# A transformer block kernel: parts of the layer norms of chunks 0 and 1 moved ahead into the stage before

## The chip, the cores and the metric

One Trainium2 chip, all 8 cores. Each core works alone on its 4096 of the 32768 tokens; there is no exchange between cores. The metric is the device time of the slowest core in microseconds. Engines are named as the profile names them: PE (TensorE), PEld (its weight loads), DVE (VectorE), ACT (ScalarE), POOL (GpSimd) and SP (SyncE, which issues the DMAs).

## The reference

```python
x = L0_attn_x                      # (4, 8192, 1024)
x = x + attn_ref(layernorm(x))     # differential attention over the heads of one token,
                                   # then an FFN 1024 -> 4096 -> 1024 with relu, both pre-norm
x = x + ffn_ref(layernorm(x))      # FFN 1024 -> 4096 -> 1024, inputs, weights and hidden
                                   # values rounded to 8-bit fixed point
...
def _layernorm(x, axis=-1, eps=1e-5):
    m = jnp.mean(x, axis=axis, keepdims=True)
    v = jnp.var(x, axis=axis, keepdims=True)
    return (x - m) / jnp.sqrt(v + eps)
```

Each layer norm needs, for every token (a partition of the chip), the sum of its 1024 values and the sum of their squares; then mean, variance and `exp(-0.5 * ln(v + eps))`; then one pass that subtracts the mean and multiplies.

## The kernel before

**Blocks, stages, chunks.** After a preparation that scales, rounds and stores the weights as five images `simg` in DRAM (128 x 32768 bf16 each), a core runs 8 blocks of 512 tokens. A block is 4 chunks of 128 tokens, kept in SBUF as `XS` (f32). Each block goes through five stages (`sidx` 0 to 4), all four chunks through one stage before the next: attention, first and second half of the relu FFN, first and second half of the quantised FFN. "Half" is 2048 of the 4096 hidden values. Every stage has its own weight image, loaded by one DMA into one of two buffers `WB` (L1035); the load waits until PE is done with the stage that used the buffer before, and it stands in SP's queue behind all DMAs that the stages before have issued.

**The front of a chunk.** `ln_stats` (L472) computes the statistics: a row sum on DVE (L473), a Square with accumulation on ACT (L474), five operations of one column on DVE (L476 to L480), Ln and Exp on ACT (L482, L483). With `compound=True` (attention, where two layer norms follow each other) there are more, ending with Exp L493. They pass through the small tiles `SM` and `SM2`. `attn_front` (L526) then writes the normalised chunk to `UB` or `UB2` (even and odd chunks) with one POOL pass (L544). `ffn_front` (L816) does it on DVE: one pass (L825), or for the quantised FFN four passes (L829 to L835). In the second half of an FFN it does nothing. The transposes of `UB` on PE and their copies by ACT (L506, L510) follow: `attn_fq` into `HT`, `ffn_front_T` into `HTB`.

**The order of work.** There is no scheduler: every engine runs its instructions in the order in which the Python code calls them. A wait on a semaphore stands in the engine's queue ahead of the instruction, and all behind it waits too; every DVE, ACT and POOL instruction also waits for its predecessor to be complete.

- The attention stage (`stage_attn_pipelined`, L780) runs the front of chunks 0 and 1 first. Then for each chunk k: evacuations and DVE transposes of chunk k+1, front of k+2, `attn_combine(k)` (PE, L658), `attn_in2(k)` (four ACT copies L669, a DVE transpose L674), scores, the second product (L686), the norm over heads (`attn_rms`: L705 to L739, with POOL's L722 beside DVE's L718), softmax of k+1, projections of k+2, output projection (`attn_fmwo`, L759), and `attn_conn(k)`: POOL's pass L772 and the addition L777 on DVE. For k = 3 there is no other chunk to work on in between.
- An FFN stage (`stage_ffn_pipelined`, L966) runs for each chunk cm: front of cm+1, first product in two parts (`ffn_w1h`, L871), evacuation of part 0 (`ffn_evach`: ACT L886, or in the quantised FFN ACT L893 and L895, then DVE L899), transposes (`ffn_hidTh`), evacuation of part 1, second product (`ffn_w2h`, L929), transposes, second product, and `ffn_residual`: DVE adds `PB` to `XS` (L946). The second relu stage reloads the chunk of x by DMA into `SQ` and adds it (L952). The last stage writes y and loads the next block's chunk into `XS`, both from SP's queue.
- The next stage begins in code with `ffn_front(0)` or `attn_front(0)`, behind the last `attn_conn(3)` or `ffn_residual(3)`.

Of the kernel before, what the change touches and what calls it, by code (L numbers as in the profile page):

```python
# [6 lines left out]
F32 = mybir.dt.float32  # L7
# [78 lines left out]
def build_program():  # L86
# [57 lines left out]
    SM = sb("sm", [128, 16], F32)  # L144
# [327 lines left out]
    def ln_stats(xap, compound):  # L472
        em.op("dve", lambda e: e.reduce_sum(SM[:, 0:1], xap.rearrange("p (a b) -> p a b", a=1), axis=AX.X), inc="sDVE")  # L473
        em.op("act", lambda e: e.activation(TRASH, xap, AF.Square, accum_out=SM2[:, 0:1]), inc="sACT")  # L474
        W("dve", "sACT", em.val("sACT"))
        em.op("dve", lambda e: e.tensor_scalar(SM[:, 0:1], SM[:, 0:1], 1.0 / 1024.0, None, ALU.mult), inc="sDVE")  # L476
        em.op("dve", lambda e: e.tensor_mul(SM2[:, 1:2], SM[:, 0:1], SM[:, 0:1]), inc="sDVE")
# [5 lines left out]
        em.op("act", lambda e: e.activation(SM[:, 1:2], SM2[:, 5:6], AF.Exp, scale=-0.5), inc="sACT")  # L483
        if compound:
# [8 lines left out]
            em.op("act", lambda e: e.activation(SM[:, 2:3], SM2[:, 10:11], AF.Exp, scale=-0.5), inc="sACT")  # L493
# [27 lines left out]
    def ubp(c):  # L521
        return UB if c % 2 == 0 else UB2
# [3 lines left out]
    def attn_front(c, xl):  # L526
        st = AST.setdefault(c, {})
# [5 lines left out]
        if c - 3 in AST and "applied_p" in AST[c - 3]:  # L533
            W("act", "sPOOL", AST[c - 3]["applied_p"])
            W("act", "sDVE", AST[c - 3]["applied_d"])
        if c - 2 in AST and "ht_pe" in AST[c - 2]:
            W("pool", "sPE", AST[c - 2]["ht_pe"])
        if c - 1 in AST and "ub" in AST[c - 1]:
            W("dve", "sPOOL", AST[c - 1]["ub"])
            W("act", "sPOOL", AST[c - 1]["ub"])  # L540
# [239 lines left out]
    def stage_attn_pipelined(wb, v_wload, xl, bnd):  # L780
        AST.clear()
        attn_front(0, xl)
# [8 lines left out]
        for k in range(NCH):  # L791
# [174 lines left out]
    def stage_ffn_pipelined(blk, wb, v_wload, half, quant, bnd, last_stage=False, xl_next=None):  # L966
        if half == 0:
            FST.clear()
        ffn_front(blk, 0, half, quant)
        W("pe", "sDVE", bnd["pc_dve"])  # L970
        ffn_front_T(0, half, ptt_free=bnd["pc_act"])
        for cm in range(NCH):
# [36 lines left out]
    for blk in range(NBLK):  # L1009
# [103 lines left out]
```

How the kernel before makes its waits and increments, by code:

```python
    def wait(self, eng, name, v):  # L64
        if v <= 0 or self.hwm[eng].get(name, 0) >= v:
            return
        self.hwm[eng][name] = v
        s = self.sems[name]
        self.ops[eng].append(lambda e, s=s, v=v: e.wait_ge(s, v))
# [1 line left out]
    def op(self, eng, fn, inc=None, by=1):  # L71
        if inc is None:
            self.ops[eng].append(fn)
            return None
        if eng in ("dve", "act", "pool"):
            self.wait(eng, inc, self.val(inc))
        v = self.inc(inc, by)
        s = self.sems[inc]
        self.ops[eng].append(lambda e, fn=fn, s=s, by=by: fn(e).then_inc(s, by))
        return v
# [5 lines left out]
def build_program():  # L86
# [955 lines left out]
                xln = {}  # L1042
                bnd = stage_ffn_pipelined(blk, par, (wsem, wl), sidx - 3, True, bnd,
                                          last_stage=last, xl_next=xln)
                if last:
                    xl = xln
            prev_pe_done[par] = em.val("sPE")
            gidx += 1
    finals = [("sXY%d" % c, em.val("sXY%d" % c)) for c in range(NCH)]
    for _s, _v in finals:
        em.ops["sp"].append(lambda e, _s=_s, _v=_v: e.wait_ge(em.sems[_s], _v))
    with nc.Block() as block:
        block.sync(lambda e: ([f(e) for f in em.ops["sp"]], None)[1])
```

## Time and profile before

| | us |
|---|---|
| median of 2 runs | 5568.31 (5564.37 to 5572.24) |
| the profiled execution, its own time | 5568.35 |
| its span on the slowest core (core 2) | 5566.7 |
| spans of the 8 cores | 5503.8 to 5566.7 |
| preparation, to the first block | about 598 |
| one block (1241 to 1862) | 621 |
| of it: attention stage (1246 to 1495) | 249 |
| the two relu stages | 168 |
| the two quantised stages | 199 |

In the block from 1241 to 1862 PE is busy for 399 of 621 us, DVE for 169, ACT for 162, POOL for 69, and PE's mean granted clock is 0.81 of full speed. The share differs by stage: in the attention stage PE is busy for 113 of 249 us at a clock of 0.64, in the second relu stage for 76 of 84 at 1.00. All times of the timeline are counted from the start of the span. A timeline row gives start, duration, engine, line, operation, tiles and, in brackets, how long the engine was idle before it and for whom. In this profile a matmul row with "x16" is a merged group of sixteen.

### The profile page before, as it was taken

How to read it: one execution, taken by the hardware profiler on the slowest of the kernel's cores; microseconds unless marked ns; L12 is line 12 of the kernel's file. 1: busy time of each engine (PE TensorE's matmuls, PEld its weight loads, DVE VectorE, ACT ScalarE, POOL GpSimd, SP SyncE). 2: the span in 40 equal slices, each digit the busy share in tenths (PEclk: the TensorE clock that was granted, in tenths of full speed). 3: DMA queues.
4: the chain of work that ended last, by engine and by line, in shares of the span. 5: the costliest groups of instructions: out<-in, count | busy, mean ns of one | idle time of the engine just before them, and what ended most of it. 6: DMA issues, size and time to landing. Idle time of an engine off the chain costs nothing.

```text
span 5566.7 us, 60264 instructions; the slowest of 8 cores (5503.8 to 5566.7 us)
## 1 busy us (share of the span) xinstructions
PE 3331.6 (60%) x22881; PEld 1490.6 (27%) x22881; DVE 1414.7 (25%) x1825; ACT 1502.8 (27%) x2167; POOL 620.4 (11%) x258
## 2 busy tenths in 40 slices
PE   4400246684586547675577547675578548665678
PEld 0000123232232223232233223223233223223233
DVE  0011152213412242213311242214311341214221
ACT  2234222232223222232223222232223222322223
POOL 4000031001200030002200030002100130002100
PEclk8755568896698768896798768887699769886799
DMA  6765701413103401322112301321121301330130
GB/s 168 241 196 174 233 1 61 136 39 114 61 23 117 148 1 61 136 68 84 61 46 99 144 1 65 132 99 54 61 83 69 137 7 62 129 151 1 61 136 16
DMA packets 45948, 511.46 MB, mean 92 GB/s; under 512 B 9177, under 2 KB 9178, under 8 KB 37854
## 3 DMA queue, kind: packets, MB, share of 16 engines
q1 hardware_dynamic: 44514, 505.50, 25.3%
q0 software_dynamic: 1152, 2.10, 0.3%
q8 instruction: 189, 3.10, 0.2%
q14 instruction: 93, 0.76, 0.1%
HBM read 453.05 MB, written 58.72 MB: 92 GB/s over the span
## 4 chain that ended last, share of the span: by engine, by line
PE 53%; DMA 14%; DVE 13%; ACT 12%; issue 6%; POOL 1%; SPq 0%; DVEq 0%; another core or an unknown queue 0%; ACTq 0%; POOLq 0%
PE pa L871 15%; PE pb L929 15%; DMA wb<-simg 7%; PE pa L568 5%; PE pc L506 3%; PE pc L686 3%; PE pc L759 3%; PE pa L622 3%; PE pa L517 3%; PE pb L575 2%; ACT t1q L510 2%; DMA qt<-q1t 2%; DVE xr L718 2%; ACT t1k L510 1%; DMA sq<-w1t 1%
## 5 line engine op out<-in xcount | busy, mean ns | idle before, releaser
L871 PE MATMUL pa<-wb,htb 128*128 128x512 bf16 x4096 | 957.9, 388 | 149.9 <-DMA wb<-simg 110.5
L871 PEld LDWEIGHTS pa<-wb,htb 128*128 128x128 bf16 x4096 | 390.0, 99 | 714.3 <-issue 309.6
L929 PE MATMUL pb<-wb,t1q 128*128 128x512 bf16 x2048 | 503.0, 402 | 81.3 <-ACT t1q L510 81.3
L929 PE MATMUL pb<-wb,t1k 128*128 128x512 bf16 x2048 | 465.4, 380 | 84.0 <-ACT t1k L510 84.0
L946 DVE TENSOR_TENSOR xs<-xs,pb 128x1024 f32<-128x1024 f32 x128 | 156.3, 1221 | 1384.6 <-PE pb L929 732.3
L544 POOL TENSOR_SCALAR ub<-xs,sm 128x1024 bf16<-128x1024 f32 x32 | 121.0, 3782 | 3329.3 <-ACT sm L493 3032.5
L568 PE MATMUL pa<-wb,ht 128*128 128x512 bf16 x1024 | 287.0, 450 | 175.6 <-DMA wb<-simg 164.8
L506 PE MATMUL pb<-idn,ub 128*128 128x128 bf16 x256 | 32.3, 305 | 575.4 <-POOL sm L546 431.7
L722 POOL TENSOR_TENSOR xr<-qt,factb 128x512 bf16<-128x512 bf16 x64 | 239.9, 3749 | 610.1 <-ACT factb L712 605.3
L929 PEld LDWEIGHTS pb<-wb,t1q 128*128 128x128 bf16 x2048 | 200.9, 102 | 343.8 <-issue 155.5
L929 PEld LDWEIGHTS pb<-wb,t1k 128*128 128x128 bf16 x2048 | 191.7, 98 | 316.6 <-issue 106.3
L899 DVE TENSOR_SCALAR htok<-sq 128x1024 bf16<-128x1024 f32 x128 | 88.8, 694 | 718.4 <-ACT sq L895 718.4
L893 ACT ACTIVATE qt<-pa 128x1024 f32<-128x1024 f32 x128 | 131.1, 1024 | 514.0 <-PE pa L517 491.6
L686 PE MATMUL pc<-htb,at2t 32*32 32x64 bf16 x4096 | 123.8, 281 | 219.4 <-DVE at2t L674 114.9
L510 ACT COPY t1q<-pc 128x512 bf16<-128x512 bf16 x256 | 150.1, 586 | 344.9 <-PE pc L506 333.8
L506 PE MATMUL pc<-idn,htok 128*128 128x128 bf16 x2048 | 160.1, 222 | 130.8 <-ACT htb L510 93.8
L510 ACT COPY t1k<-pc 128x512 bf16<-128x512 bf16 x256 | 150.1, 586 | 302.6 <-PE pc L506 291.3
L886 ACT ACTIVATE htok<-pa 128x1024 bf16<-128x1024 f32 x128 | 131.1, 1024 | 340.4 <-PE pa L517 332.9
L622 PE MATMUL pa<-htb 32*32 32x32 bf16 x4096 | 119.2, 219 | 165.4 <-DVE htb L605 164.1
L568 PEld LDWEIGHTS pa<-wb,ht 128*128 128x128 bf16 x1024 | 112.0, 112 | 343.4 <-issue 265.3
L718 DVE TENSOR_TENSOR xr<-qt,factb 128x512 bf16<-128x512 bf16 x64 | 188.2, 2940 | 31.6 <-ACT factb L712 28.3
L474 ACT ACTIVATE qt<-xs 128x1024 f32<-128x1024 f32 x96 | 101.4, 1057 | 336.7 <-DVE xs L946 151.0
(144 smaller groups left out, 3424.0 us busy)
## 6 DMA issues: line engine op xcount, KB each, us to landing
xs<-x SPq DMA_DIRECT2D x32, 512.0 KB, 4.4
sq<-x SPq DMA_DIRECT2D x32, 512.0 KB
y<-xs SPq DMA_DIRECT2D x32, 512.0 KB, 2.6
qt<-w1t SPq DMA_DIRECT2D x8, 1024.0 KB
sq<-w1t SPq DMA_DIRECT2D x8, 1024.0 KB
htb<-w2t SPq DMA_DIRECT2D x16, 512.0 KB, 6.3
qt<-q1t SPq DMA_DIRECT2D x16, 512.0 KB
sq<-q1t SPq DMA_DIRECT2D x16, 512.0 KB
```

What stands on the lines that cost most here:

```text
L506: em.op("pe", lambda e, j=j, buf=buf: e.transpose(buf[:, 128 * (j % 4):128 * (j % 4) + 128], tiles(j), IDN[:]), inc="sPE")
L510: em.op("act", lambda e, g=g, buf=buf: e.copy(dst_fn(g), buf[:, 0:512]), inc="sACT")
L517: em.op("pe", lambda e, r=r, p=p, ps_ap=ps_ap: e.matmul(ps_ap, ONESB[p:p + 1, 0:128], r, start=start, stop=stop, tile_position=(p, 0)), in ...
L568: em.op("pe", lambda e, j=j, mi=mi, half=half: e.matmul(PA[:, 1024 * mi + 512 * half:1024 * mi + 512 * half + 512], HT[:, 128 * j:128 * j ...
L622: em.op("pe", lambda e, r=r, tl=tl: e.matmul(PA[32 * r:32 * r + 32, 32 * tl:32 * tl + 32], VTQ[32 * r:32 * r + 32, :].rearrange("p (w cc) ...
L686: em.op("pe", lambda e, r=r, tl=tl, tj=tj: e.matmul(PC[32 * r:32 * r + 32, 64 * tj:64 * tj + 64], AT2T[32 * r:32 * r + 32, 32 * tl:32 * tl ...
L718: em.op("dve", lambda e, f=f: e.tensor_tensor(bass.AP(XR[:].tensor, XR[:].offset + 1024 * f, [[2048, 128], [1, 16], [32, 32]]), TRASHB.rea ...
L722: em.op("pool", lambda e, f=f: e.tensor_tensor(bass.AP(XR[:].tensor, XR[:].offset + 1024 * f + 16, [[2048, 128], [1, 16], [32, 32]]), TRAS ...
L759: em.op("pe", lambda e, j=j, half=half: e.matmul(PC[:, 512 * half:512 * half + 512], HT[:, 128 * j:128 * j + 128], WB[wb][:, 24576 + 1024 ...
L871: em.op("pe", lambda e, j=j, qo=qo, base0=base0: e.matmul(PA[:, 512 * qo:512 * qo + 512], HTB[:, base0 + 128 * j:base0 + 128 * j + 128], W ...
L929: em.op("pe", lambda e, j=j, cc=cc, srcb=srcb, hh=hh: e.matmul(PB[:, 512 * cc:512 * cc + 512], srcb[:, 128 * j:128 * j + 128], WB[wb][:, 1 ...
L946: em.op("dve", lambda e: e.tensor_tensor(xap, xap, PB[:], ALU.add), inc="sDVE")
```

## The change

At three of the joints between stages, parts of the fronts of chunks 0 and 1 of the next stage are called at the end of the loop bodies of chunks 2 and 3 of the stage before (`tail_cb`):

- attention to first relu stage: `ffn_cross_front(0)` behind `attn_conn(2)` and `ffn_cross_front(1)` behind `attn_conn(3)`, statistics and the DVE pass;
- second relu stage to first quantised stage: `quant_cross_stats(0)` behind `ffn_residual(2)` and `(1)` behind `ffn_residual(3)`, statistics only;
- last stage to the next block's attention: `attn_front(0)` behind `ffn_residual(2)` and `attn_front(1)` behind `ffn_residual(3)`, statistics and the POOL pass, in 7 of the 8 blocks.

The stage that follows finds their results in `NEXT_AST` or `NEXT_FST` and leaves these parts out. `SM` grows from 16 to 24 columns, so that the FFN statistics of each chunk have columns of their own. POOL's pass waits in addition for the PE transposes that read `UB` last. SP's queue is the same.

```diff
-    def ln_stats(xap, compound):
-        em.op("dve", lambda e: e.reduce_sum(SM[:, 0:1], xap.rearrange("p (a b) -> p a b", a=1), axis=AX.X), inc="sDVE")
+    def ln_stats(xap, compound, mc=0):
+        em.op("dve", lambda e, mc=mc: e.reduce_sum(SM[:, mc:mc + 1], xap.rearrange("p (a b) -> p a b", a=1), axis=AX.X), inc="sDVE")
...
-    def attn_front(c, xl):
-        st = AST.setdefault(c, {})
+    def attn_front(c, xl, ast=None, ubgate=0):
+        A = AST if ast is None else ast
+        st = A.setdefault(c, {})
+        if "ub" in st:
+            return
...
+        if ubgate:
+            W("pool", "sPE", ubgate)
...
+            if tail_cb is not None:
+                tail_cb(k)
...
+        if "ub" in st:
+            return
+        mc = 16 + 2 * c
+        if "stats" in st:
+            W("dve", "sACT", st["stats"][1])
+        else:
+            W("act", "sDVE", em.val("sDVE"))
+            va = ln_stats(xap, compound=False, mc=mc)
+            W("dve", "sACT", va)
...
+    def ffn_cross_front(c, quant):
+        st = NEXT_FST.setdefault(c, {})
+        xap = XS[:, DM * c:DM * c + DM]
+        mc = 16 + 2 * c
+        W("act", "sDVE", AST[c]["conn"])
+        va = ln_stats(xap, compound=False, mc=mc)
+        W("dve", "sACT", va)
+        W("dve", "sPE", AST[c + 2]["ht_pe"])
+        em.op("dve", lambda e, c=c, mc=mc: e.tensor_scalar(
+            ubp(c)[:], xap, SM[:, mc:mc + 1], SM[:, mc + 1:mc + 2], ALU.subtract, ALU.mult), inc="sDVE")
+        st["ub"] = em.val("sDVE")
+
+    def quant_cross_stats(c):
+        st = NEXT_FST.setdefault(c, {})
+        xap = XS[:, DM * c:DM * c + DM]
+        W("act", "sDVE", FST[c]["res"])
+        va = ln_stats(xap, compound=False, mc=16 + 2 * c)
+        st["stats"] = (em.val("sDVE"), va)
...
+                def cb_a(k):
+                    if DBG_STAGES > 1 and k in (2, 3):
+                        ffn_cross_front(k - 2, quant=False)
+                bnd = stage_attn_pipelined(par, (wsem, wl), xl, bnd, tail_cb=cb_a)
...
+                    def cb_f(cm):
+                        if cm in (2, 3):
+                            quant_cross_stats(cm - 2)
...
+                    def cb_q(cm, xln=xln):
+                        if cm in (2, 3):
+                            attn_front(cm - 2, xln, ast=NEXT_AST,
+                                       ubgate=FST[cm - 2].get("stash_pe", 0))
```

The line numbers in the changed kernel are higher: L669 of before is L674, L693 is L698, L886 is L902, L893 is L909, L895 is L911.

**ACT at the end of the attention stage.** Before, from the output projection's copies of chunk 2 (`ht`) over the work of chunk 3 to the first evacuation of the relu FFN:

```order
L510 COPY ht<-pc 128x512 [waits sPE,sACT] x2
L669 CAST in<-pc 16x32x16 [waits sPE,sACT]
L669 CAST in<-pc 16x32x16 [waits sACT] x3
...
L510 COPY ht<-pc 128x512 [waits sPE,sACT] x2
L474 ACTIVATE qt,sm<-xs 128x1024 [waits sDVE,sACT]
L482 ACTIVATE sm<-sm 128x1 [waits sDVE,sACT]
L483 ACTIVATE sm<-sm 128x1 [waits sACT]
L510 COPY htb<-pc 128x512 [waits sPE,sACT] x2
L474 ACTIVATE qt,sm<-xs 128x1024 [waits sDVE,sACT]
L482 ACTIVATE sm<-sm 128x1 [waits sDVE,sACT]
L483 ACTIVATE sm<-sm 128x1 [waits sACT]
L886 ACTIVATE htok<-pa 128x1024 [waits sPE,sACT]
```

And in the changed kernel:

```order
L510 COPY ht<-pc 128x512 [waits sPE,sACT] x2
L474 ACTIVATE qt,sm<-xs 128x1024 [waits sACT]
L482 ACTIVATE sm<-sm 128x1 [waits sDVE,sACT]
L483 ACTIVATE sm<-sm 128x1 [waits sACT]
L674 CAST in<-pc 16x32x16 [waits sPE,sACT]
L674 CAST in<-pc 16x32x16 [waits sACT] x3
...
L510 COPY ht<-pc 128x512 [waits sPE,sACT] x2
L474 ACTIVATE qt,sm<-xs 128x1024 [waits sACT]
L482 ACTIVATE sm<-sm 128x1 [waits sDVE,sACT]
L483 ACTIVATE sm<-sm 128x1 [waits sACT]
L510 COPY htb<-pc 128x512 [waits sPE,sACT] x2
L902 ACTIVATE htok<-pa 128x1024 [waits sPE,sACT]
```

Chunk 0's Square, Ln and Exp (L474, L482, L483) now stand ahead of the four copies of chunk 3; chunk 1's stand ahead of the copy of chunk 0's transposes (`htb`), and none are left behind it.

**ACT in the second relu stage.** Before, from the copy `t1k` of chunk 2 over the evacuations of chunk 3 to chunk 0's statistics for the quantised stage:

```order
L510 COPY t1k<-pc 128x512 [waits sPE,sACT] x2
L886 ACTIVATE htok<-pa 128x1024 [waits sPE,sACT]
L510 COPY t1q<-pc 128x512 [waits sPE,sACT] x2
L886 ACTIVATE htok<-pa 128x1024 [waits sACT]
L510 COPY t1k<-pc 128x512 [waits sPE,sACT] x2
L474 ACTIVATE qt,sm<-xs 128x1024 [waits sDVE,sACT]
L482 ACTIVATE sm<-sm 128x1 [waits sDVE,sACT]
L483 ACTIVATE sm<-sm 128x1 [waits sACT]
```

And in the changed kernel, from the copy `t1k` of chunk 2 on:

```order
L510 COPY t1k<-pc 128x512 [waits sPE,sACT] x2
L474 ACTIVATE qt,sm<-xs 128x1024 [waits sDVE,sACT]
L482 ACTIVATE sm<-sm 128x1 [waits sDVE,sACT]
L483 ACTIVATE sm<-sm 128x1 [waits sACT]
L902 ACTIVATE htok<-pa 128x1024 [waits sPE,sACT]
L510 COPY t1q<-pc 128x512 [waits sPE,sACT] x2
L902 ACTIVATE htok<-pa 128x1024 [waits sACT]
L510 COPY t1k<-pc 128x512 [waits sPE,sACT] x2
L474 ACTIVATE qt,sm<-xs 128x1024 [waits sACT]
L482 ACTIVATE sm<-sm 128x1 [waits sDVE,sACT]
L483 ACTIVATE sm<-sm 128x1 [waits sACT]
```

Three statistics instructions have come in ahead of chunk 3's evacuation L902 (L886 of before).

**ACT in the last stage.** Before, from chunk 2's last copy over chunk 3 to the next block's front:

```order
L510 COPY t1k<-pc 128x512 [waits sPE,sACT] x2
L893 ACTIVATE qt<-pa 128x1024 [waits sPE,sDVE,sACT]
L895 ACTIVATE sq<-qt 128x1024 [waits sACT]
L510 COPY t1q<-pc 128x512 [waits sPE,sACT] x2
L893 ACTIVATE qt<-pa 128x1024 [waits sACT]
L895 ACTIVATE sq<-qt 128x1024 [waits sACT]
L510 COPY t1k<-pc 128x512 [waits sPE,sACT] x2
L474 ACTIVATE qt,sm<-xs 128x1024 [waits sXY0,sACT]
L482 ACTIVATE sm<-sm 128x1 [waits sDVE,sACT]
L483 ACTIVATE sm<-sm 128x1 [waits sACT]
L489 ACTIVATE sm<-sm 128x1 [waits sDVE,sACT]
L493 ACTIVATE sm<-sm 128x1 [waits sDVE,sACT]
```

And in the changed kernel:

```order
L510 COPY t1k<-pc 128x512 [waits sPE,sACT] x2
L474 ACTIVATE qt,sm<-xs 128x1024 [waits sXY0,sACT]
L482 ACTIVATE sm<-sm 128x1 [waits sDVE,sACT]
L483 ACTIVATE sm<-sm 128x1 [waits sACT]
L489 ACTIVATE sm<-sm 128x1 [waits sDVE,sACT]
L493 ACTIVATE sm<-sm 128x1 [waits sDVE,sACT]
L909 ACTIVATE qt<-pa 128x1024 [waits sPE,sACT]
L911 ACTIVATE sq<-qt 128x1024 [waits sACT]
L510 COPY t1q<-pc 128x512 [waits sPE,sACT] x2
L909 ACTIVATE qt<-pa 128x1024 [waits sACT]
L911 ACTIVATE sq<-qt 128x1024 [waits sACT]
L510 COPY t1k<-pc 128x512 [waits sPE,sACT] x2
```

The five instructions of the compound statistics stand ahead of chunk 3's evacuation; those that stood behind the last copy are now chunk 1's.

## Rows read from the trace of the kernel before

**Rows 1.** The page, part 4: the chain that ended last, share of the span by engine
```profile
PE 53%; DMA 14%; DVE 13%; ACT 12%; issue 6%; POOL 1%; SPq 0%; DVEq 0%; another core or an unknown queue 0%; ACTq 0%; POOLq 0%
```

**Rows 2.** All waits of the slowest core: us in total, times, longest us
```profile
PE pa L568 <- DMA wb<-simg: 164.8, 8, 23.9
...
PE pa L871 <- DMA wb<-simg: 110.5, 8, 17.6
```

**Rows 3.** Timeline, attention to first FFN stage; columns: start us, us, engine line op
```profile
1495.57 1.22 DVE L777 TENSOR_TENSOR xs<-sq,pc 128x1024 f32<-128x1024 f32 x1 [7.76 <-PE pc L517]
1496.89 1.22 DVE L473 TENSOR_REDUCE sm<-xs 128x1 f32<-128x1024 f32 x1
...
1499.90 0.20 ACT L483 ACTIVATE sm<-sm 128x1 f32<-128x1 f32 x1
...
1502.08 1.26 ACT L510 COPY htb<-pc 128x512 bf16<-128x512 bf16 x2 [1.97 <-PE pc L506]
...
1502.81 5.40 PE L871 MATMUL pa<-wb,htb 128*128 128x512 bf16 x16 [0.45 <-ACT htb L510]
```

**Rows 4.** Timeline, attention stage, behind conn(2)
```profile
1460.40 1.22 DVE L777 TENSOR_TENSOR xs<-sq,pc 128x1024 f32<-128x1024 f32 x1 [6.99 <-PE pc L517]
...
1463.06 2.57 ACT L669 CAST in<-pc 16x512 bf16<-16x512 f32 x4 [9.86 <-PE pc L658]
```

**Rows 5.** Timeline, second FFN stage, chunks 2 and 3
```profile
1648.74 1.02 ACT L886 ACTIVATE htok<-pa 128x1024 bf16<-128x1024 f32 x1 [8.06 <-PE pa L517]
1649.57 1.23 DVE L952 TENSOR_TENSOR xs<-xs,sq 128x1024 f32<-128x1024 f32 x1 [3.88 <-DMA sq<-x]
...
1653.03 0.61 PE L506 MATMUL pc<-idn,htok 128*128 128x128 bf16 x8
```

**Rows 6.** Timeline of PE, first FFN stage, then a stretch with granted clock (last but two)
```profile
1535.89 0.61 PE L506 MATMUL pc<-idn,htok 128*128 128x128 bf16 x8 [1.43 <-ACT htb L510]
1537.15 5.29 PE L929 MATMUL pb<-wb,t1q 128*128 128x512 bf16 x16 [0.65 <-ACT t1q L510]
...
1543.86 3.61 PE L929 MATMUL pb<-wb,t1k 128*128 128x512 bf16 x16 [0.65 <-ACT t1k L510]
...
1538.00:1539.00 1.00, 1.00 (x4) 0.50 0.00 0
```

**Rows 7.** Timeline, last FFN stage, chunks 2 and 3
```profile
1843.11 1.22 DVE L946 TENSOR_TENSOR xs<-xs,pb 128x1024 f32<-128x1024 f32 x1 [5.83 <-PE pb L517]
...
1847.44 1.03 ACT L893 ACTIVATE qt<-pa 128x1024 f32<-128x1024 f32 x1 [8.12 <-PE pa L517]
...
1849.79 0.69 DVE L899 TENSOR_SCALAR htok<-sq 128x1024 bf16<-128x1024 f32 x1 [5.45 <-ACT sq L895]
...
1851.68 0.61 PE L506 MATMUL pc<-idn,htok 128*128 128x128 bf16 x8
...
1855.90 0.69 DVE L899 TENSOR_SCALAR htok<-sq 128x1024 bf16<-128x1024 f32 x1 [5.42 <-ACT sq L895]
...
1856.85 0.61 PE L506 MATMUL pc<-idn,htok 128*128 128x128 bf16 x8 [0.30 <-DVE htok L899]
```

**Rows 8.** Timeline, last FFN stage to the next block's attention stage
```profile
1863.75 1.22 DVE L473 TENSOR_REDUCE sm<-xs 128x1 f32<-128x1024 f32 x1
...
1867.90 0.20 ACT L493 ACTIVATE sm<-sm 128x1 f32<-128x1 f32 x1 [0.48 <-DVE sm L491]
1868.39 3.78 POOL L544 TENSOR_SCALAR ub<-xs,sm 128x1024 bf16<-128x1024 f32 x1 [378.52 <-ACT sm L493]
...
1872.74 1.01 PE L506 MATMUL pb<-idn,ub 128*128 128x128 bf16 x8 [10.49 <-POOL sm L546]
...
1897.28 9.58 PE L568 MATMUL pa<-wb,ht 128*128 128x512 bf16 x32 [23.52 <-DMA wb<-simg]
```

**Rows 9.** Two lines: duration ns min/median/max, first and last start us
```profile
L718 DVE TENSOR_TENSOR xr<-qt,factb x64: 2379/3426/3837, 721.7 to 5187.0; 128x512 bf16<-128x512 bf16 x64
...
L772 POOL TENSOR_SCALAR sq<-xs,sm x32: 3781/3782/4742, 735.4 to 5192.4; 128x1024 f32<-128x1024 f32 x32
```

More of the change, by code:

```diff
@@ L482, in ln_stats @@
         em.op("act", lambda e: e.activation(SM2[:, 5:6], SM2[:, 4:5], AF.Ln), inc="sACT")
-        em.op("act", lambda e: e.activation(SM[:, 1:2], SM2[:, 5:6], AF.Exp, scale=-0.5), inc="sACT")
+        em.op("act", lambda e, mc=mc: e.activation(SM[:, mc + 1:mc + 2], SM2[:, 5:6], AF.Exp, scale=-0.5), inc="sACT")
         if compound:
@@ L492, in ln_stats @@
             W("act", "sDVE", em.val("sDVE"))
-            em.op("act", lambda e: e.activation(SM[:, 2:3], SM2[:, 10:11], AF.Exp, scale=-0.5), inc="sACT")
+            em.op("act", lambda e, mc=mc: e.activation(SM[:, mc + 2:mc + 3], SM2[:, 10:11], AF.Exp, scale=-0.5), inc="sACT")
         return em.val("sACT")
@@ L532, in attn_front @@
         W("pool", sx, vx)
[L533 to L540, printed above, removed]
+        if c - 3 in A and "applied_p" in A[c - 3]:
+            W("act", "sPOOL", A[c - 3]["applied_p"])
+            W("act", "sDVE", A[c - 3]["applied_d"])
+        if c - 2 in A and "ht_pe" in A[c - 2]:
+            W("pool", "sPE", A[c - 2]["ht_pe"])
+        if ubgate:
+            W("pool", "sPE", ubgate)
+        if c - 1 in A and "ub" in A[c - 1]:
+            W("dve", "sPOOL", A[c - 1]["ub"])
+            W("act", "sPOOL", A[c - 1]["ub"])
         va = ln_stats(xap, compound=True)
@@ L1000, in stage_ffn_pipelined @@
             ffn_residual(blk, cm, half, quant, last_stage=last_stage, xl_next=xl_next)
+            if tail_cb is not None:
+                tail_cb(cm)
         return {"pa_act": max(FST[3]["evA0"][0], FST[3]["evA1"][0]),
@@ L1042, in build_program @@
                 xln = {}
+                cb_q = None
+                if last and blk + 1 < NBLK:
+                    def cb_q(cm, xln=xln):
+                        if cm in (2, 3):
+                            attn_front(cm - 2, xln, ast=NEXT_AST,
+                                       ubgate=FST[cm - 2].get("stash_pe", 0))
                 bnd = stage_ffn_pipelined(blk, par, (wsem, wl), sidx - 3, True, bnd,
-                                          last_stage=last, xl_next=xln)
+                                          last_stage=last, xl_next=xln, tail_cb=cb_q)
                 if last:
```

35 lines of the change are left out of this document (20 added, 15 removed).

## The prediction

> **What bounds the kernel now.** I read the page first, for the chain that ended last, then the waits, then PE's order of time, then all engines around the five places that the change touches. The chain has PE for 53% of the span; DMA, DVE and ACT have 14, 13 and 12% [rows 1]. So PE bounds it, and what can be won or lost is time in which PE stands still, plus what its clock makes of that. At the joints of the stages PE waits for the weight image twice in a block: 164.8 us over the 8 attention stages and 110.5 us over the 8 third stages [rows 2]. Ahead of these it waits for a normalised chunk too, and the change works on that wait only. Where the weight image comes later than the chunk, an earlier chunk buys nothing.
>
> The sum is made against the profiled execution: span 5566.7, own time 5568.35, the median of the runs 5568.31. All stretches are of block 1 on core 2; the others repeat it.
>
> **Joint of attention and first FFN stage, the gain.** Before: `attn_conn(3)` ends at 1496.79 (1495.57 + 1.22), the row sum starts at 1496.89, Exp (L483) ends at 1500.10, the chunk is written and transposed, ACT's first copy starts at 1502.08 and PE's weight product at 1502.81, 0.73 behind it [rows 3]. After: chunk 0 lies ready, so PE transposes right behind `conn(3)`. But ACT cannot copy the result out yet: chunk 1's statistics now stand ahead of that copy on ACT, and their row sum stands behind `conn(3)` on DVE. They take the same time as chunk 0's did, so Exp ends at 1500.10 again, the copy starts at 1500.20 (0.10 is the usual step between two instructions of an engine, as from 1496.79 to 1496.89), the product at 1500.93. Gain 1502.81 − 1500.93 = 1.88, times 8 = 15.0. What is late next is chunk 1's chain, not the transposes; that is why so little of the 6.02 from the end of `conn(3)` to the product goes. PE's first products run slowly there (5.40 for 16 [rows 3]) and I leave that as it is.
>
> **The same edit's price in the attention stage.** Chunk 0's front now stands behind `conn(2)`. On DVE that is a row sum and five small operations, and on ACT, Ln and Exp (L482, L483), which wait for them, stand ahead of the four L669 copies of chunk 3. `conn(2)` ends at 1461.62 [rows 4]; sum from 1461.72; Exp ends 3.21 after the sum's start, as in rows 3 (1500.10 − 1496.89), so 1464.93; L669 starts at 1465.03 in place of 1463.06. From there to chunk 3's output projection everything waits for the thing before it, so 1.97 goes to the end: times 8 = +15.8. L825 itself (0.81) fits while ACT copies. The first edit is thus worth −15.0 + 15.8 = +0.8, nothing.
>
> **Second to third stage, the statistics ahead.** At the joint itself nothing is won. PE waits 110.5 / 8 = 13.8 for the image there after the chunk has come [rows 2]; the change moves neither SP's queue nor the request for the image, which stands in it behind the last residual's load. Chunk 1's statistics also simply stand where chunk 0's stood. The price is again inside the stage. After the residual of chunk 2, DVE waits for the reload of x, and L952 ends at 1650.80 (1649.57 + 1.23) [rows 5]. The new sum starts at 1650.90, Exp ends at 1654.11, and only then may ACT do L886 of chunk 3, which was at 1648.74 before. It takes 1.02: 1654.21 to 1655.23. PE needs it for the transposes that started at 1653.03; they start at 1655.36 (0.13 for the semaphore, as between the copy's 0.59 and the product in rows 3, rounded). Delay 2.33, times 8 = +18.6; PE has nothing else in its queue, and the request for the next image moves back with it.
>
> **PE's clock in that stall.** Before, PE ran there without a hole. Rows 6 show a smaller hole: after 1.43 of idling, eight transposes and another 0.65, the granted clock is 0.50 (the 1.2 GHz level) at 1538, and the sixteen products take 5.29. Sixteen of the same shape take 3.61 where it stays at 1.00 (2.4 GHz), as [rows 6] shows for the next group. At 1.43 this happens in some places only; at 2.33 + 0.15 I expect it nearly everywhere. Price 5.29 − 3.61 = 1.68; bounds 0 and 8 × 1.68. I take 8 × 1.68 = +13.4, because the hole is longer than one that already pays.
>
> **Last stage, next block's attention front.** At the block's joint nothing is won either: before, the sum starts at 1863.75, the POOL pass at 1868.39, and PE starts on the image at 1897.28 after 23.52 of idling [rows 8]. Chunk 0's front has long been done by then. The price stands behind the residual of chunk 2: L946 ends at 1844.33, the new sum starts at 1844.43, and ACT is free of the five-step chain 4.35 later (1863.75 to 1868.10 in rows 8), at 1848.78. L893 of chunk 3 starts at 1848.88 in place of 1847.44, L895 ends 2.18 later at 1851.06, L899 can start at 1851.23. PE's transposes were at 1851.68 and waited only for PE itself, L899 having ended at 1850.48 [rows 7]. If L899 runs at its 0.69 they now start at 1852.18: +0.50.
>
> But POOL runs L544 for 3.78 from 1849.07 (0.29 behind ACT, as in rows 8) to 1852.85, just across L899. No row of before has such a DVE pass beside a long POOL pass. The nearest: L772 takes 3.78 usually and 4.74 at most, and DVE's L718, 512 elements, 2.4 to 3.8 beside POOL's L722, where a DVE pass over 1024 elements, L946, takes 1.22 [rows 7, 9]. So the two engines do hinder each other here. Bounds: 0.50, or waiting until L544 is over: 1852.85 + 0.69 + 0.26 (from L899's end at 1856.59 to PE's 1856.85 in rows 7) = 1853.80, so 2.12. I take 2.12, times 7 joints = +14.8. A hole of that size costs the clock as above, 1.68, less the 0.30 for which the next transposes waited for DVE anyway [rows 7]: 1.38 × 7 = +9.7.
>
> On this the Trainium skill, page "SBUF — State Buffer", section "Who interferes with whom", says that VectorE in a two-port mode and GpSimd share a pair of ports under an exclusive lock, held for the whole instruction, and counts `tensor_scalar` among the operations that can enter it. By that rule L899 waits for the whole of L544, the upper bound; no run here shows it yet for this pair.
>
> **The sum.** 5568.35 − 15.0 + 15.8 + 18.6 + 13.4 + 14.8 + 9.7 = 5625.7: 57.3 us, about 1.0%, more. A measurement of this kernel can tell about 2% from no change, so this is "within 2%".
>
> **The rivals.**
> - L899 is not held. For it: DVE's copies and POOL could be slowed only where both work on two inputs, as L718 and L722 do. Against: L772 has one. Then the last stage costs 0.50 × 7 = 3.5 in place of 24.5: 5604.7.
> - The clock stays up in the new holes. For it: after 1.43 it often stays. Against: rows 6. Then −13.4 − 9.7: 5602.6.
> - Not slower: the chunk, not the image, ends the wait at the block's joint. The releaser is inferred from semaphores, and PE does stand 10.49 for the chunk before it stands for the image [rows 8]. If the image had been there by 1872.7, the front made early would save 10.49 × 7 = 73.4, and the whole would be 57.3 − 73.4 = −16.1: 5552. Against: PE starts on the image only at 1897.28, 23.52 after those transposes. It decides from the point at which the landing comes before the transposes.
> - The change doesn't do what it says: at two of its three joints that is my forecast. If it cost nothing inside the stages either, the time would be 5568 − 15 = 5553.
>
> **How the numbers follow.** Forecast 0.45; L899 not held 0.25; clock stays up 0.13; image not last 0.06; free of charge 0.04; something unseen 0.07. The range 5580 to 5642 takes in the first three, also the second and third together (5568.35 + 0.8 + 18.6 + 3.5 = 5591), and above the forecast the case that the clock takes a little more than 1.68 per hole; it leaves out the two below 5568 and most of the unseen. Below 5457 (over 2% faster) I see nothing worked out, 0.03; above 5680 (over 2% slower) the holes would have to cost twice as much, 0.04; within 2% 0.93.
>
> **What would show it.** Right: PE waits for the simg image longer by some 10 us at each block joint, while its wait for POOL is gone; a hole of about 2.3 ahead of chunk 3's first transposes in the second FFN stage of each block, with L886 right behind L483; products of 5 us behind it at clock 0.50; L669 of chunk 3 about 3.4 behind `conn(2)`; in the last stage L899 starting or ending late, after POOL's pass is over. Wrong: no hole there, so that ACT did its work in another order than written; L899 at 0.69 beside POOL; a product at the attention joint starting earlier than 1.5 us before its old place; or a shorter stretch between the last residual of a block and the first attention product.

## The result, and the profile after

| | before | after |
|---|---|---|
| median of all runs of the comparison, us | 5568.31 | 5615.02 |
| profiled execution, own time, us | 5568.35 | 5601.51 |
| its span on the slowest core, us | 5566.7 | 5599.8 |

The ratio after / before is 1.0075 [1.0052, 1.0099]: 42 us more, from 29 to 55. In some executions the cores of one die run at a lower granted clock; the ratios leave these out, the medians don't. The forecast was 5625.7 us, with a range of 5580 to 5642.

The chain that ended last, of the changed kernel, by engine:

```profile
PE 51%; DMA 15%; DVE 14%; ACT 12%; issue 6%; POOL 1%; DVEq 0%; SPq 0%; another core or an unknown queue 0%; ACTq 0%; POOLq 0%
```

It is that of [rows 1] with PE two points lower and DMA and DVE one point higher. The waits of the changed kernel's slowest core (core 4; us in total, times, longest):

```profile
PE pa L573 <- DMA wb<-simg: 224.8, 8, 33.5
...
PE pa L887 <- DMA wb<-simg: 108.1, 8, 17.2
...
PE pc L506 <- ACT htok L902: 24.8, 8, 3.7
```

The first is the image wait of the attention stage (L568 of before in [rows 2]). It has grown because the wait for POOL that stood ahead of it is gone, and the image comes when it came: the eight waits are 60 us longer in sum. The last is new: PE waits once in each block, 3.1 us, for the evacuation of chunk 3 in the second relu stage.

**Where the time went.** A view by stretch shows more than the totals do. The table is worked out from rows of both traces, as a mean over 8 blocks and 8 cores (the first line over 7 blocks). "res(c)" is the start of the addition that belongs to the residual of chunk c (L946; L962 in the changed kernel), "conn(c)" is the end of L777 (L782), "product" is the start of the first weight product of a stage. By the scatter from core to core a mean is uncertain by about 0.5 us in the two lines of the image (the first and the seventh) and by 0.2 at most in the others.

```
us in one block                                  before   after
res(3) of the last stage -> attention product     30.06   29.57
attention product -> conn(2)                     185.94  186.27
conn(2) -> conn(3)                                35.57   37.93
conn(3) -> first product of the relu FFN           6.05    4.10
... -> res(2) of the second relu stage           142.08  141.76
res(2) -> res(3), second relu stage               19.17   23.40
res(3) -> first product of the quantised FFN      27.60   26.77
... -> res(2) of the last stage                  148.31  147.70
res(2) -> res(3), last stage                      19.32   20.07
sum                                              614.09  617.57
```

With the first line 7 times and the others 8 times, the kernel takes 28.3 us more; the spans of the two slowest cores differ by 33.1. Each of the stretches that the prediction named has its rows.

*Attention stage and its joint* (timeline of the changed kernel, block 1, core 4, answering to [rows 4] and [rows 3]; start us, us, engine line op):

```profile
1465.79 1.22 DVE L782 TENSOR_TENSOR xs<-sq,pc 128x1024 f32<-128x1024 f32 x1 [7.32 <-PE pc L517]
...
1469.06 0.16 DVE L477 TENSOR_TENSOR sm<-sm 128x1 f32<-128x1 f32 x1 [0.46 <-DVE sm L476]
...
1470.73 2.57 ACT L674 CAST in<-pc 16x512 bf16<-16x512 f32 x4
...
1505.29 1.22 DVE L473 TENSOR_REDUCE sm<-xs 128x1 f32<-128x1024 f32 x1
...
1505.45 1.01 PE L506 MATMUL pc<-idn,ub 128*128 128x128 bf16 x8 [1.72 <-DVE xs L782]
...
1508.55 1.26 ACT L510 COPY htb<-pc 128x512 bf16<-128x512 bf16 x2
...
1509.28 5.03 PE L887 MATMUL pa<-wb,htb 128*128 128x512 bf16 x16 [2.83 <-ACT htb L510]
```

L674 starts 3.72 behind the end of `conn(2)` (1467.01), where the forecast had 3.41. The difference is a pause: L477 starts 0.46 us after the end of L476 instead of the usual 0.10. In 48 of the 64 attention stages of all blocks and cores L674 starts 3.4 behind `conn(2)`, in 16 it starts 3.7 behind it. At the joint `conn(3)` ends at 1505.19 and the product comes 4.09 later, 1.93 sooner than in [rows 3]. The transposes start 0.26 behind `conn(3)` and end at 1506.46, but the copy of their result stands behind chunk 1's statistics on ACT and starts 2.09 later.

*Second relu stage*, answering to [rows 5], and a stretch with the granted clock (last but two in its row):

```profile
1655.34 1.23 DVE L968 TENSOR_TENSOR xs<-xs,sq 128x1024 f32<-128x1024 f32 x1 [3.72 <-DMA sq<-x]
1656.66 1.22 DVE L473 TENSOR_REDUCE sm<-xs 128x1 f32<-128x1024 f32 x1
...
1659.99 0.20 ACT L483 ACTIVATE sm<-sm 128x1 f32<-128x1 f32 x1
1660.28 1.02 ACT L902 ACTIVATE htok<-pa 128x1024 bf16<-128x1024 f32 x1
...
1661.56 0.61 PE L506 MATMUL pc<-idn,htok 128*128 128x128 bf16 x8 [2.76 <-ACT htok L902]
...
1662.82 5.06 PE L945 MATMUL pb<-wb,t1q 128*128 128x512 bf16 x16 [0.65 <-ACT t1q L510]
```

```profile
1664.00:1665.00 1.00, 1.00 (x4) 0.50 0.00 0
```

The same products before:

```profile
1654.29 3.61 PE L929 MATMUL pb<-wb,t1q 128*128 128x512 bf16 x16 [0.65 <-ACT t1q L510]
```

The hole stands where the prediction put it: L902 right behind L483, PE idle for 2.76, and behind it sixteen products in 5.06 at clock 0.50 in place of 3.61. The clock falls behind this hole in all 8 blocks of all 8 cores.

*Last stage*, answering to [rows 7]:

```profile
1852.21 1.22 DVE L962 TENSOR_TENSOR xs<-xs,pb 128x1024 f32<-128x1024 f32 x1 [5.83 <-PE pb L517]
...
1857.98 1.02 ACT L909 ACTIVATE qt<-pa 128x1024 f32<-128x1024 f32 x1
1858.18 3.78 POOL L549 TENSOR_SCALAR ub<-xs,sm 128x1024 bf16<-128x1024 f32 x1 [360.63 <-PE pa L887]
...
1860.33 0.69 DVE L915 TENSOR_SCALAR htok<-sq 128x1024 bf16<-128x1024 f32 x1 [2.79 <-ACT sq L911]
...
1861.28 0.61 PE L506 MATMUL pc<-idn,htok 128*128 128x128 bf16 x8 [0.65 <-DVE htok L915]
...
1862.54 3.61 PE L945 MATMUL pb<-wb,t1q 128*128 128x512 bf16 x16 [0.65 <-ACT t1q L510]
```

All executions of that evacuation (line L915: duration ns min/median/max, first and last start us, forms):

```profile
L915 DVE TENSOR_SCALAR htok<-sq x128: 693/694/695, 1083.5 to 5589.1; 128x1024 bf16<-128x1024 f32 x128
```

POOL's pass runs from 1858.18 to 1861.96. L915 starts in its middle and takes 0.69, as all 128 of its executions do. PE's transposes come 7.85 behind the end of the residual, against 7.35 before: 0.50 later. The hole is 0.65, and the products behind it keep 3.61.

This holds for most of the 56 joints (7 blocks, 8 cores), but not for all. In each of them L915 starts 2.1 to 2.4 into POOL's pass. The stretch from res(2) to res(3) is 19.32 before; after, it is 19.81 to 20.30 in 47 joints, at a clock of 1.00, and 21.35 to 21.83 in 9, at a mean clock of 0.92. In those 9 the clock has fallen behind a hole of 0.65 too, and it costs 1.54 more.

*The block's joint*, answering to [rows 8]:

```profile
1872.03 1.22 DVE L962 TENSOR_TENSOR xs<-xs,pb 128x1024 f32<-128x1024 f32 x1 [5.83 <-PE pb L517]
...
1873.61 0.70 PE L506 MATMUL pb<-idn,ub 128*128 128x128 bf16 x8 [1.76 <-DVE xs L962]
...
1876.58 0.86 SPq L201 DMA_DIRECT2D wb<-simg  x2
...
1877.51 0.20 ACT L493 ACTIVATE sm<-sm 128x1 f32<-128x1 f32 x1 [0.48 <-DVE sm L491]
1877.80 1.26 ACT L510 COPY ht<-pb 128x512 bf16<-128x512 bf16 x2
...
1906.97 5.21 PE L573 MATMUL pa<-wb,ht 128*128 128x512 bf16 x13 [32.66 <-DMA wb<-simg]
```

The transposes of chunk 0 now start 0.36 behind the residual; their copy stands behind chunk 1's last Exp (L493) on ACT, and PE then idles for 32.66 until the image is there. SP issues the image's DMA 3.33 behind the last residual, after the DMA of y and the load of x.

### The profile page after: what moved, and what is told of

The parts are those of the page before. It is cut to its first block, busy times and chain, and to the rows that moved or that the text cites. A ratio compares the mean times of both kernels' runs of the same rounds, so it can differ in the third digit from the quotient of the medians.

```text
span 5599.8 us, 60239 instructions; the slowest of 8 cores (5523.6 to 5599.8 us)
## 1 busy us (share of the span) xinstructions
PE 3345.6 (60%) x22881; PEld 1492.8 (27%) x22881; DVE 1413.8 (25%) x1825; ACT 1502.9 (27%) x2167; POOL 621.4 (11%) x258
## 4 chain that ended last, share of the span: by engine, by line
PE 51%; DMA 15%; DVE 14%; ACT 12%; issue 6%; POOL 1%; DVEq 0%; SPq 0%; another core or an unknown queue 0%; ACTq 0%; POOLq 0%
PE pb L945 15%; PE pa L887 14%; DMA wb<-simg 7%; PE pa L573 5%; PE pc L506 3%; PE pc L691 3%; PE pc L764 3%; PE pa L627 3%; PE pa L517 2%; PE pb L580 2%; ACT t1q L510 2%; DVE xr L723 2%; ACT t1k L510 1%; DMA qt<-q1t 1%; DMA sq<-w1t 1%
## 5 line engine op out<-in xcount | busy, mean ns | idle before, releaser
L962 DVE TENSOR_TENSOR xs<-xs,pb 128x1024 f32<-128x1024 f32 x128 | 156.3, 1221 | 1438.1 <-PE pb L945 772.2
L549 POOL TENSOR_SCALAR ub<-xs,sm 128x1024 bf16<-128x1024 f32 x32 | 121.3, 3789 | 3272.8 <-PE pa L887 2528.8
L915 DVE TENSOR_SCALAR htok<-sq 128x1024 bf16<-128x1024 f32 x128 | 88.8, 694 | 718.3 <-ACT sq L911 718.3
L909 ACT ACTIVATE qt<-pa 128x1024 f32<-128x1024 f32 x128 | 131.1, 1024 | 481.4 <-PE pa L517 461.9
L902 ACT ACTIVATE htok<-pa 128x1024 bf16<-128x1024 f32 x128 | 131.1, 1024 | 302.9 <-PE pa L517 294.1
L506 PEld LDWEIGHTS pc<-idn,htok 128*128 128x128 bf16 x2048 | 123.3, 99 | 262.1 <-issue 262.1
```

Source lines behind the costliest of these rows:

```text
L506: em.op("pe", lambda e, j=j, buf=buf: e.transpose(buf[:, 128 * (j % 4):128 * (j % 4) + 128], tiles(j), IDN[:]), inc="sPE")
L902: em.op("act", lambda e, lo=lo: e.activation(HTOK[:, lo:lo + 1024], PA[:, lo:lo + 1024], AF.Relu), inc="sACT")
L962: em.op("dve", lambda e: e.tensor_tensor(xap, xap, PB[:], ALU.add), inc="sDVE")
```

## The experiments

### One joint alone

The three parts of the change can be switched off one by one, since the next stage finds nothing prepared and then does its own front. The first kernel keeps only the part at the attention joint:

```diff
-                if sidx == 2 and DBG_STAGES > 3:
+                if False and sidx == 2:
...
-                if last and blk + 1 < NBLK:
+                if False and last:
```

The second kernel keeps only `quant_cross_stats`, the third only the next block's `attn_front`; in both `cb_a` is off with `if False and k in (2, 3)`.

> Only the attention-to-relu part of the change is on (ffn_cross_front for chunks 0 and 1); the other two callbacks are off. Theory 1 (order in ACT's queue): the gain of 1.9 us a block at the joint and the loss of 2.0 to 2.4 ahead of chunk 3's L669 copies cancel, 8 x (2.2 - 1.9) = +2, so 5566 to 5575 beside a before of 5568. Rival (the whole rise comes from the attention stage, the part with the most instructions moved): 5595 or more.

> Only the statistics for the quantised stage are taken ahead (quant_cross_stats). Theory 1: one hole of 2.3 us a block ahead of chunk 3's transposes plus 1.7 us of products at the lower clock behind it, 8 x 4.0 = +32, so about 5600. If the clock stays up behind the hole, 8 x 2.3 = +19, 5587. Rival (the rise is in the last stage, where POOL's pass holds DVE): no more than +5 here.

> Only the next block's attention front is taken ahead. Theory 1 as the trace of the changed kernel shows it (DVE's evacuation pass runs at its 0.69 us beside POOL's pass): 7 x 0.5 to 0.75 = +3.5 to +5, about 5573. Theory as it stood in the prediction (the evacuation pass waits until POOL's pass is over and the clock falls in the hole): +24.5, about 5593.

Measured: attention joint alone 0.9981 [0.9952, 1.001], the statistics alone 1.0028 [1.0, 1.0056], the next block's front alone 0.9987 [0.9956, 1.0017]. The ratios can't separate the three, and that of the statistics is below the 1.0057 that 5600 would have been. The stretches can separate them, since each part moves only its own:

```
us in one block                   before  attn.  stats  next   whole
conn(2) -> conn(3)                 35.57  38.05  35.53  35.56  37.93
conn(3) -> product                  6.05   4.09   6.09   6.09   4.10
res(2) -> res(3), second relu      19.17  19.17  23.49  19.17  23.40
res(2) -> res(3), last stage       19.32  19.36  19.36  20.13  20.07
```

So each price is that of its own part, and they add up. The attention part gains 1.96 and pays 2.48, the statistics pay 4.32, and the next block's front pays 0.81 (a sum over 7 joints, spread over 8 blocks). With that front alone, L915 again takes 693 to 696 ns.

### Ahead of the addition in place of behind it

If the place in the queues makes the price, the same parts called one step earlier should lose it. They then stand ahead of `attn_conn` and `ffn_residual`, in time in which ACT and DVE wait for PE:

```diff
-            attn_conn(k)
             if tail_cb is not None:
                 tail_cb(k)
+            attn_conn(k)
...
-            ffn_residual(blk, cm, half, quant, last_stage=last_stage, xl_next=xl_next)
             if tail_cb is not None:
                 tail_cb(cm)
+            ffn_residual(blk, cm, half, quant, last_stage=last_stage, xl_next=xl_next)
```

> All three parts on, but each callback is called ahead of attn_conn or ffn_residual of chunks 2 and 3, where DVE has 6 to 13 us of idling, and not behind it. Theory 1 (what costs is only the place in the queues): no hole is left, and at the attention joint the product starts 4.3 us earlier a block: 5568 - 8 x 4.3 = 5534, ratio 0.994. The two joints with a weight image give nothing. Rival (the fronts cost by themselves, wherever they stand, by contention or by the semaphores added): no faster than 5568. Second rival (an earlier chunk does help at the joints with an image, since POOL's pass and the reload are part of the wait): 5450 or less.

Measured: 0.9893 [0.9858, 0.9928], 60 us less than before (40 to 79). The attention joint of this kernel, block 1 of its slowest core (core 5), timeline:

```profile
1483.77 0.81 DVE L1036 TENSOR_SCALAR ub<-xs,sm 128x1024 bf16<-128x1024 f32 x1 [0.82 <-ACT sm L483]
...
1486.72 1.22 DVE L782 TENSOR_TENSOR xs<-sq,pc 128x1024 f32<-128x1024 f32 x1 [2.14 <-PE pc L517]
...
1488.23 0.61 PE L506 MATMUL pc<-idn,ub 128*128 128x128 bf16 x8 [1.75 <-DVE xs L782]
1488.76 1.26 ACT L510 COPY htb<-pc 128x512 bf16<-128x512 bf16 x2 [5.17 <-PE pc L506]
...
1489.49 3.61 PE L887 MATMUL pa<-wb,htb 128*128 128x512 bf16 x16 [0.65 <-ACT htb L510]
```

Chunk 1's statistics and pass are over before the addition of chunk 3 starts. The product follows that addition by 1.55, and it runs at 3.61 instead of the 5.40 of [rows 3]: behind idle times of 1.75 and 0.65 the clock stays up here, though it had fallen behind the 1.43 of [rows 6]. By stretch, `conn(3)` to product is 1.54 (before 6.05), the stretch behind it 139.82 (142.08), `conn(2)` to `conn(3)` 35.32, second relu stage 19.17, last stage 19.28. All prices are gone and the joint gains 4.51, with 2.26 behind it from the clock: in that stretch PE is busy for 121.76 in place of 124.04 us and idle for 18.06 as against 18.04, at a mean granted clock of 0.987 in place of 0.972. The forecast ratio was 0.994; what it lacked was that clock. The two image waits stay: 30.38 and 27.18.

### The weight image asked for early

Before, the image of a stage is asked for on SP at that stage's start in code, behind all DMAs of the stage before. Here it is asked for one stage earlier, with the same waits (its buffer has been free since the stage before the current one):

```diff
-            wl = dma(WB[par][:], simg[sidx][:], inc=wsem)
+            if gidx == 0:
+                wnext = load_image(0)
+            wsem, wl = wnext
+            if gidx + 1 < NBLK * DBG_STAGES:
+                wnext = load_image(gidx + 1)
```

It was put into the kernel before, the changed kernel, and the kernel with the parts ahead.

> The kernel before, with one edit: the weight image of the next stage is requested at the start of the current stage, ahead of the stage's other DMAs in SP's queue (as soon as PE is done with the stage that used the buffer). Theory 1 (at the two joints with an image the image ends the wait, because its request stands behind the last residual's DMAs): the wait at the block joint falls from 30.1 us behind the last residual to the 11.8 us that the front takes, 7 x 18.3 = -128, and at the joint to the quantised stage from 27.6 to about 13, 8 x 14 = -112: about 5330, ratio 0.957. Rival (the image would come no sooner, since the transfer is slowed by something else in that stretch): ratio over 0.99.

> The changed kernel with the same edit of the request. Now an earlier chunk counts at the block joint: product 6.5 us behind the last residual in place of 11.8, 7 x 5.3 = -37, against +2 +32 +4 for the places in the queues: the same as e5 within 0.3% by theory 1. Rival (an earlier chunk stays without effect even when the image is there): 0.7% above e5, as the change is above before.

> e4 (fronts ahead of the residual) with the same edit. Theory 1: block joint 3.1 us in place of 11.8 (7 x 8.7 = -61), quantised joint 3.9 less (-31), attention joint and the clock behind it as in e4 (-54): about 145 below e5, ratio to before about 0.93. Rival as for e6: only e4's 1.1% below e5.

The profiled execution of the first took 5338.17 us, its other three 5478.07 to 5544.49; there was no ratio for it. The second gave 0.9573 [0.9477, 0.9669], the third 0.9291 [0.9179, 0.9403]. The first and the third were measured again:

> The kernel before with the weight image requested a stage early, again, for an interval. From e5's segments: 7 x (30.1 - 11.8) + 8 x (27.6 - 15.7) = 128 + 95 = 223 less: about 5345, ratio 0.960, at or a little below e6's 0.957.

> Fronts ahead of the residual and the image a stage early, again, for an interval and a profile whose clock is not lowered by another cause. From e5 and e4: block joint 2.9 in place of 11.8, quantised joint 3.6 less, attention joint 4.5 and its clock 2.3 less: 7 x 8.9 + 8 x 10.4 = 145 below e11, about 5195, ratio 0.932.

Measured: 0.9582 [0.9546, 0.9617] for the kernel before with the early image, median 5342.59; 0.9303 [0.9273, 0.9332] with the parts ahead as well, median 5187.77. That one beats both kernels, the one before by 7.0%. The block's joint with the early image alone (core 6):

```profile
1821.14 1.22 DVE L946 TENSOR_TENSOR xs<-xs,pb 128x1024 f32<-128x1024 f32 x1 [5.83 <-PE pb L517]
...
1831.46 1.01 PE L506 MATMUL pb<-idn,ub 128*128 128x128 bf16 x8 [10.50 <-POOL sm L546]
...
1832.93 9.40 PE L568 MATMUL pa<-wb,ht 128*128 128x512 bf16 x32 [0.45 <-ACT ht L510]
```

And with the parts ahead as well (core 0):

```profile
1792.89 1.22 DVE L962 TENSOR_TENSOR xs<-xs,pb 128x1024 f32<-128x1024 f32 x1
1793.43 3.78 POOL L549 TENSOR_SCALAR ub<-xs,sm 128x1024 bf16<-128x1024 f32 x1 [15.22 <-ACT sm L493]
1794.47 0.61 PE L506 MATMUL pb<-idn,ub 128*128 128x128 bf16 x8 [2.17 <-DVE xs L962]
1795.00 1.26 ACT L510 COPY ht<-pb 128x512 bf16<-128x512 bf16 x2 [1.87 <-PE pb L506]
...
1795.73 8.57 PE L573 MATMUL pa<-wb,ht 128*128 128x512 bf16 x32 [0.65 <-ACT ht L510]
```

In the first PE waits 10.50 for the chunk and not for the image at all: what [rows 8] show as two waits is now one. In the second that wait is gone too. At the joint to the quantised stage PE no longer waits for the image either. By stretch:

```
us in one block              before  image   image+   image+
                                     early   change   ahead
res(3) last -> product        30.06   11.78     6.52    2.88
conn(2) -> conn(3)            35.57   35.61    38.04   35.28
conn(3) -> product             6.05    6.05     4.10    1.52
res(2) -> res(3), 2nd relu    19.17   19.17    23.04   19.17
res(3) -> quantised product   27.60   15.68    15.44   12.21
res(2) -> res(3), last        19.32   19.32    20.24   19.29
sum of all stretches         614.09  585.07   584.98  564.54
```

With the image early, the change as made is worth 0.09 a block by these sums: its gains at the joints (5.26, 1.95 and 0.24) and its prices within the stages (2.43, 3.87 and 0.92) cancel. A net so small isn't certain: on cores 4 to 7 alone the two sums are 585.4 and 582.8, since on cores 0 to 3 of the changed kernel six stretches are 15 to 24 us longer than elsewhere. What the image hid at the block's joint is a gain of 5.26, and not the 10.49 at which the third rival priced it. With the parts ahead the gain there is 8.90. The difference of 3.64 fits ACT's copy `ht`, which stands behind the statistics of chunk 1 in the changed kernel's rows and not in the last rows above; that copy alone was not moved. Called ahead, the same parts are worth 20.5 a block.

### A POOL pass beside DVE passes

The prediction let L899 wait for the whole of POOL's pass. Here the kernel before gets, at the first quantised stage, a POOL pass of the kind of L544 for chunk 0, started together with DVE's four quantising passes, and chunk 1's statistics wait for it. Its output goes to a tile in which nobody reads it.

```diff
+            if c == 0:
+                W("pool", "sDVE", em.val("sDVE"))
...
+                em.op("pool", lambda e: e.tensor_scalar(
+                    AT2T[:], xap, SM[:, 0:1], SM[:, 3:4], ALU.subtract, ALU.mult), inc="sPOOL")
```

> The kernel before with one added POOL pass per block (f32 in SBUF to bf16 in SBUF, 1024 columns, the form of L544), started beside DVE's four quantising passes L829 to L835 of chunk 0, in the wait for the image; its output is not used, so the result is the same. If DVE's passes and POOL's exclude each other: the later three of the four passes start only when POOL's 3.78 us are over, or POOL's pass is stretched by theirs, some 3 us more for all together. If they don't: 0.81, 0.69, 0.69, 0.69 and 3.78, side by side.

Measured: 5572.35 in one run, and this timeline (block 1, core 4; 8 such passes):

```profile
1682.74 0.81 DVE L839 TENSOR_SCALAR sq<-xs,sm 128x1024 f32<-128x1024 f32 x1
1682.98 4.66 POOL L836 TENSOR_SCALAR at2t<-xs,sm 128x1024 bf16<-128x1024 f32 x1 [185.69 <-DVE sm L831]
1683.65 1.50 DVE L841 TENSOR_SCALAR sq<-sq 128x1024 f32<-128x1024 f32 x1
1685.26 0.69 DVE L843 TENSOR_SCALAR sq<-sq 128x1024 f32<-128x1024 f32 x1
1686.06 0.69 DVE L845 TENSOR_SCALAR ub<-sq 128x1024 bf16<-128x1024 f32 x1
```

POOL takes 4.66 in place of 3.78 and one DVE pass 1.50 in place of 0.69: both pay some 0.8 near the start of the POOL pass. The two DVE passes behind run at 0.69 inside POOL's span. All eight passes of this core show the same: in seven POOL takes 4.66, in one 4.36, and L841 takes 1.50 each time. So there is a hindrance between the two engines, but not one that lasts for the whole pass. It doesn't come with every overlap either: in the kernel with the parts ahead and the image early, POOL's L549 starts at 1793.43 in the middle of DVE's addition L962, and they take their usual 3.78 and 1.22. Two limits of this reading: the profile's spans of POOL are rough, and L915 was tried only where it starts 2.1 us or more into the pass.

### The change once more

The whole change and the statistics alone were measured again, since their ratios lay close together.

> The changed kernel again, on the same chip as the statistics part alone (e10). The first measurement gave 1.0075 (1.0052 to 1.0099), while the three parts alone gave 0.998, 1.003 and 0.999. Theory 1 (the whole is the sum of the places in the queues, 8 x 4.6 = +37): 1.0065, within 1.004 to 1.009. Rival (the first measurement was high, and the image waits take part of it back, as the mean over all cores suggests with +3.5 a block): 1.002 to 1.005.

> The statistics for the quantised stage alone, again. Theory 1: nearly the whole rise comes from here, 8 x 4.2 = +34, ratio 1.006; e9 minus e10 is 0.0005 to 0.001. Rival (part of the hole is taken back by a shorter wait for the image, as e2's segments suggest with 26.4 in place of 27.6 us): 1.003, as in e2.

Measured: 1.0062 [1.0024, 1.01] and 1.0049 [1.0021, 1.0078]. By stretch the change costs 34.6 us here and the statistics alone 18.2. The second relu stage has 23.48 and 23.50. Of the 34.6, some 5 come from two cores on which the stretch before res(2) takes 166 and 161 us once, in place of 142. Both ratios lie near what was expected (1.0065 and 1.006), but their intervals reach down to the rivals, so the stretches carry the argument and not the ratios.

## Why the prediction was right, and where it was wrong

The verdict, within 2%, was right, and 5625.7 against a median of 5615.02 is close; but the sum of 57.3 is larger than the 42 us measured (29 to 55). The range would have held the result with the last stage's term right or wrong. Point by point, as forecast and as measured in the two profiles of the changed kernel (each stretch times 8, the block's joint times 7):

- **Gain at the attention joint: −15.0; measured −15.6.** It went as argued. The transposes are ready, the copy isn't, since chunk 1's Exp stands ahead of it. One sign that the prediction named for being wrong, a product more than 1.5 us before its old place, contradicts its own forecast of 1.88 and says nothing.
- **Price ahead of chunk 3's L669: +15.8; measured +18.9 and +19.2.** The mechanism was right. The forecast took block 1 of one core for all: there L669 had started 1.44 behind `conn(2)`, in the mean over blocks and cores it was 1.30, and L674 starts 3.46 behind it, so 2.16 and not 1.97 later. The pauses that make the start 3.7 in 16 of 64 stages are in this mean. The further 0.2 of the 2.36 was not traced.
- **Hole in the second relu stage and its clock: +18.6 and +13.4, together 32.0; measured +33.8 and +34.5.** In block 1 the hole is 2.76 and the products cost 5.06 − 3.61 = 1.45 more; the expected fall of the clock came in all 64 stages. The experiment with this part alone shows +4.32 a block at this place and none at the others.
- **Last stage: +14.8 and +9.7, together 24.5; measured +6.0 and +7.1.** This is the step that failed: "waiting until L544 is over". The rival "L899 is not held" had 0.50 per joint, and the rows show 0.50. The mean over the 56 joints is 0.86: 0.50, then 0.25 for the 9 joints in which the clock falls behind the hole (9 × 1.54 / 56), and about 0.1 for longer chains in blocks 0, 4 and 5 (0.48, 0.20 and up to 0.17). So the clock term of 9.7 was wrong in the main too: the nine falls cost some 1.7 us in all. The forecast took the upper bound since [rows 9] show a POOL pass and DVE passes slowed by each other. But that DVE pass, L718, has two inputs, and how far into POOL's pass they start was not asked. The Trainium skill, page "SBUF — State Buffer", section "Who interferes with whom", has the lock held for the whole instruction. The trace does not agree: L915 ran in 0.69 from 2.15 us into a pass of 3.78, and in the added pass two DVE passes ran at 0.69 inside 4.66. The measurement decides.
- **Both image joints: 0; measured −3.4 and −2.0 at the block's joint, −6.6 and −5.0 at the quantised one.** That nothing is won at the joints by a chunk that is ready is shown by the early image: only with it does the wait fall. Why the image waits are slightly shorter after the change is open. A difference of two such means is uncertain by some 0.7 a block, 5 in all. Kernels that leave a joint as it was differ as much from the kernel before: with the next block's front alone the quantised joint takes 26.44 in place of 27.60, and with the statistics alone the block's joint takes 29.15 and 29.20 in place of 30.06. So it may all be chance.
- The three other stretches differ by −4.8 and −3.7 in sum, of which the forecast had nothing; they are uncertain by some 2.3. Their cause is open.

With 6 in place of 24.5 the forecast would have been 5607, the rival's 5604.7 nearly, and by stretch the change costs 28.3 and 34.6. The ratio's interval begins at 29. The chance of 0.25 for that rival was too low, beside 0.45 for the forecast. Of the other rivals, "clock stays up" is refuted in the second relu stage and holds in 47 of the 56 joints of the last one, where the hole was 0.65. "Image not last" is refuted by the rows that answer [rows 8], with their wait of 32.66. Had the image come earlier, that rival's price of 73.4 would still have been too high: 5.26 × 7 = 36.8. "Free of charge" is refuted by the stretches; it becomes true when the parts are called ahead.

## What to carry to other kernels

Work that is moved earlier in code takes a place in an in-order queue: look for what stands behind it there, and put it into a stretch in which that engine waits anyway, ahead of the wait and not behind it. Here one call moved by one line in two functions turned a loss of 0.6 to 0.8% into a gain of 1.1%. And where two waits follow each other, end the one that comes last first: asking for the weights one stage earlier was worth 4.2%, and only then did the chunk that lay ready pay at the block's joint.

## What was unexpected of the hardware

- In these rows DVE and POOL passes over SBUF hinder each other only for a part of the pass: POOL 4.66 for 3.78 and one DVE pass 1.50 for 0.69, then two DVE passes at 0.69 while POOL still runs. The DVE pass that starts 2.15 us into the POOL pass pays nothing.
- Between two one-column DVE operations there is sometimes an idle time of 0.46 or 0.30 in place of 0.10, with no other releaser than the predecessor. It shifts all that waits for the chain by 0.36 or 0.20. The places are not random. Of the steps between L476 and L480 in the kernel before, six have such a pause, and they are the same six of the program on all 8 cores; the kernel with the image early, whose DVE program is the same, has them at the same six. The changed kernel has eight, the same in both of its profiled executions. So the pause goes with the place in the instruction stream; its cause was not found.
- The clock does not go by the length of the last hole alone. Behind 2.76 of idling, the transposes and another 0.65, sixteen products took 5.06; behind 1.43 they took 5.29 in [rows 6], and behind 1.75 3.61 in the kernel with the parts ahead. Behind the 0.65 ahead of the transposes in the last stage the clock fell in 9 joints and stayed up in 47. What decides was not tried. At the attention joint the clock gave half as much (2.26 a block, in the stretch behind it) as the shorter wait itself (4.51).
